# Sparse attention: VectorE ranks two units in turn, and the ring of score buffers grows from five to eight

### What does this kernel compute?

```python
scores = einsum('bhqd,bhkd->bhqk', q, k) / sqrt(hd)        # b=4, h=16, s=1024, hd=16
vals, idx = top_k(scores, 16)
sparse = zeros_like(scores).at[rows, idx].set(vals)
attn = softmax(sparse, axis=-1)
out = einsum('bhqk,bhkd->bhqd', attn, v)
```

### What was edited?

The ring `R` goes from 5 to 8 slots, and `cut` gets two slots. The steps of TensorE and ScalarE that follow the mask run two ticks later. On VectorE the old step `next_largest` is split: `without` strikes out the first eight of unit k, and `threshold` takes the second eight one tick later, after the first `MAX8` of the next unit. The maximum of a dense unit moves into `threshold`, and the mask has lag 2 instead of 1.

```diff
-        R, RT = 5, 10
+        R, RT = 8, 10
-        cut = s.sb("cut", [P, SEQ])
+        cut = s.sb("cut", [P, 2, SEQ])
+        def order(k):
+            return (k // BLKU * GROUP + k % BLKU) % 2
 # TensorE
-            long_ticks(e, BATCH, ROUNDS, U, [(0, scores), (5, turn), (8, outputs1), (7, outputs0), (9, turn_back)])
+            long_ticks(e, BATCH, ROUNDS, U, [(0, scores), (7, turn), (10, outputs1), (9, outputs0), (11, turn_back)])
 # ScalarE
-            long_ticks(e, BATCH, ROUNDS, U, [(0, copy), (4, exp), (5, copy_turned), (8, outputs_out), (12, store)])
+            long_ticks(e, BATCH, ROUNDS, U, [(0, copy), (6, exp), (7, copy_turned), (10, outputs_out), (14, store)])
 # VectorE
-            def largest(bi, r, u, phase):
+            def first_eight(bi, r, u, phase):
+                if dense(u):
+                    return
                 n, z = unit(bi, r, u), u % R
                 e.wait_ge(copied, n + 1 + 2)
                 e.sem_inc(passed, 1)
-                if dense(u):
-                    e.reduce_max(m8[:, z, 0:1], sb[:, z, :], AX_X).then_inc(thr_ok, 1)
-                else:
-                    e.max(m8[:, z, 0:8], sb[:, z, :]).then_inc(dve, 1)
+                e.max(m8[:, z, 0:8], sb[:, z, :]).then_inc(dve, 1)
...
-            def next_largest(bi, r, u, phase):
+            def without(bi, r, u, phase):
                 if dense(u):
                     return
-                n, sn, z = unit(bi, r, u), sparse_no(bi, r, u), u % R
+                sn, z = sparse_no(bi, r, u), u % R
                 e.wait_ge(dve, 2 * sn + 1)
                 e.sem_inc(passed, 1)
-                e.match_replace(cut[:], m8[:, z, 0:8], sb[:, z, :], NEG).then_inc(dve, 1)
-
                 e.tensor_scalar(negm[:, z:z + 1], m8[:, z, 0:1], 0.0, -1.0, ALU.max, ALU.mult)
-                e.wait_ge(dve, 2 * sn + 2)
-                e.sem_inc(passed, 1)
-                e.max(m8[:, z, 8:16], cut[:]).then_inc(thr_ok, 1)
+                e.match_replace(cut[:, order(u), :], m8[:, z, 0:8], sb[:, z, :], NEG).then_inc(dve, 1)
+
+            def threshold(bi, r, u, phase):
+                n, z = unit(bi, r, u), u % R
+                if dense(u):
+                    e.wait_ge(copied, n + 1 + 2)
+                    e.sem_inc(passed, 1)
+                    e.reduce_max(m8[:, z, 0:1], sb[:, z, :], AX_X).then_inc(thr_ok, 1)
+                else:
+                    e.wait_ge(dve, 2 * sparse_no(bi, r, u) + 2)
+                    e.sem_inc(passed, 1)
+                    e.max(m8[:, z, 8:16], cut[:, order(u), :]).then_inc(thr_ok, 1)
...
-            long_ticks(e, BATCH, ROUNDS, U, [(0, largest), (1, mask), (9, divide), (0, next_largest)])
+            long_ticks(e, BATCH, ROUNDS, U, [(0, first_eight), (2, mask), (1, threshold), (11, divide), (0, without)])
```

### What did one profiled run look like?

How to read it: one execution, slowest core, us unless ns; L and a number is a source line. 1 busy time by engine, 2 the same in 40 slices (tenths; PEclk the granted TensorE clock), 3 DMA queues, 4 the chain that set the end, 5 groups by cost and what they waited for, 6 DMA issues and landing times. The chain is left out here.

```text
span 3850.1 us, 79576 instructions
## 1 busy us (share of the span) xinstructions
PE 3127.5 (81%) x22688; PEld 2109.2 (55%) x22689; DVE 2927.7 (76%) x5231; ACT 2406.8 (63%) x4175; POOL 2512.0 (65%) x1418
## 2 busy tenths in 40 slices
PE   7848878788778888788888888786989956699899
PEld 4525545455555555455555555455767744588566
DVE  4449999999999999999999999993643345455444
ACT  3338878888888888888888888883424423122211
POOL 1248988898888898888888888892630046710121
PEclk9968888888888888988888888886999978899999
DMA  4470100140100141000051010003532256522332
GB/s 133 170 137 21 36 22 23 45 82 24 37 21 24 36 77 37 26 32 21 24 92 34 24 37 20 25 20 130 188 97 83 82 182 200 178 78 67 119 126 87
DMA packets 233436, 278.78 MB, mean 72 GB/s; under 512 B 28756, under 2 KB 198740, under 8 KB 232788
## 3 DMA queue, kind: packets, MB, share of 16 engines
q1 hardware_dynamic: 196770, 207.36, 19.0%
q0 software_dynamic: 16384, 48.25, 3.7%
q10 hardware_dynamic: 19890, 18.44, 1.5%
HBM read 136.10 MB, written 137.89 MB: 71 GB/s over the span
## 5 line engine op out<-in xcount | busy, mean ns | idle before, releaser
L803 POOL TENSOR_SCALAR at_w<-at_sb,at_m 128x784 f32<-128x784 f32 x512 | 1148.3, 2243 | 250.5 <-DVE at_m L763 215.4
L621 PE MATMUL at_pT<-ident,at_w 128*128 128x128 f32 x5120 | 852.1, 319 | 309.8 <-ACT at_wT L704 278.5
L621 PEld LDWEIGHTS at_pT<-ident,at_w 128*128 128x128 f32 x5120 | 678.2, 163 | 721.7 <-ACT at_wT L704 496.0
L806 POOL TENSOR_TENSOR at_w<-at_w,at_sb 128x784 f32<-128x784 f32 x512 | 949.6, 1855 | 42.7
L684 ACT ACTIVATE at_sb<-at_pS 128x1024 f32<-128x1024 f32 x640 | 669.1, 1046 | 362.6 <-PE at_pS L609 201.6
L704 ACT ACTIVATE at_wT<-at_pT 128x512 f32<-128x512 f32 x1280 | 705.7, 617 | 7.5 <-PE at_pT L621 7.1
L763 DVE MAX8 at_m<-at_cut 128x8 f32<-128x1024 f32 x512 | 628.6, 1228 | 46.3
L740 DVE MAX8 at_m<-at_sb 128x8 f32<-128x1024 f32 x512 | 620.1, 1211 | 53.4 <-ACT at_sb L684 35.3
L694 ACT ACTIVATE at_w<-at_w,at_negm 128x1024 f32<-128x1024 f32 x512 | 596.4, 1165 | 46.2 <-POOL at_w L806 43.3
L758 DVE MATCH_REPLACE8 at_cut<-at_m,at_sb 128x1024 f32<-128x1024 f32 x512 | 618.2, 1207 | 1.9 <-issue 1.8
L611 PE MATMUL at_pS<-at_k,at_q 96*128 96x512 bf16 x1024 | 350.2, 428 | 67.3 <-issue 38.0
(11 more groups left out here) (269 smaller groups left out, 3939.6 us busy)
## 6 DMA issues: line engine op xcount, KB each, us to landing
scr_xs<-at_zero SPq DMA_DIRECT2D x28, 1408.0 KB, 6.1
e_xb<-scr_xs SPq DMA_DIRECT2D x144, 128.0 KB, 2.0
scr_ys<-e_yb SPq DMA_DIRECT2D x144, 128.0 KB, 1.7
at_q<-scr_qP SPq DMA_DIRECT2D x96, 128.0 KB, 4.9
at_k<-scr_kP SPq DMA_DIRECT2D x96, 128.0 KB, 7.4
scr_o<-at_o ACTq DMA_DIRECT2D x64, 128.0 KB, 1.8
rt_o<-scr_o SPq DMA_DIRECT2D x16, 512.0 KB, 5.1
e_raw<-in_e_w POOLq DMA_DIRECT2D x16, 512.0 KB, 4.8
```

Source lines behind the costliest of these rows:

```text
L621: m = e.transpose(pT[:, j, (c % 4) * P:(c % 4 + 1) * P], w[:, u % R, c * P:(c + 1) * P], ident[:])
L803: e.tensor_scalar(w[:, z, CUT:], sb[:, z, CUT:], m8[:, z, TOPK - 1:TOPK], None, ALU.is_ge).then_inc(pmask, 1)
L806: e.tensor_tensor(w[:, z, CUT:], w[:, z, CUT:], sb[:, z, CUT:], ALU.mult).then_inc(pmask, 1)
```

### What were the times without the change?

| What | Value |
|---|---|
| Time, median of 3 runs (lowest to highest) | 3839.17 us (3838.69 to 3844.82) |
| Time of the profiled execution | 3851.86 us |
| Span of the profiled execution | 3850.1 us |
| VectorE busy over the span | 2927.7 us (76%) |
| TensorE busy over the span | 3127.5 us (81%) |
| GpSimd busy over the span | 2512.0 us (65%) |
| ScalarE busy over the span | 2406.8 us (63%) |

### What was predicted before the run?

VectorE was taken to set the pace in the attention stage, GpSimd next. Removing the wait takes off 92 us, about 9 come back for filling, draining and GpSimd's lag: 3756 us, 8 chances in 10 between 3735 and 3797.

### Faster or slower?

About level: a run takes 0.21% more time than it did.

The changed kernel takes 3851.47 us (median of 12 runs, 3845.87 to 3855.21) beside 3841.6 us before (12 runs, 3838.69 to 3848.03). The ratio is 1.0021, with a 95% interval from 1.0013 to 1.0028: slightly slower, where 3756 us was forecast. In the two profiled executions the spans are 3848.3 and 3850.1 us, so the profile doesn't show the 0.2%, and where it comes from stays open; the profiled execution of the kernel before, 3851.86 us, lay above all twelve of its timed runs. The question is where the forecast gain of some 90 us went.

What follows compares the result with a forecast made beforehand.

Steps and rivals of the forecast that it cites:

- the forecast gain of some 90 us: VectorE in the attention stage: up to 0.18 us saved at each of 512 second MAX8s, 92 us in all.
- The wait: VectorE's second MAX8 needs the finished MATCH_REPLACE8; the negation between them was to cost 0.05 us instead of 0.23.
- The change removes no VectorE work: VectorE in the attention stage: the change only removes a wait on VectorE's own result, up to 92 us.
- the ring: Larger ring for later exponential and transposes: gives slack, should cost only a few us of filling and draining.
- All of it lies on the path: Attention stage: the whole VectorE saving, up to 92 us, was to shorten the kernel.
- GpSimd as the next limit at 16.7 us per group: Attention stage: GpSimd at 4.17 us per sparse unit still fits under VectorE's 17.7 us group, 1 us to spare.
- take off 0.7: VectorE's group of four sparse and one dense unit was to fall from 18.4 to about 17.7 us.
- its operations were to stretch by 12% in the worst case: GpSimd's group takes 18.7 us when VectorE runs without gaps: some 35 us more, 3874 us; slower by over 0.2%: 0.07.

### Why was the prediction wrong?

**The wait was named rightly, and it went.** The prediction said that VectorE's second MAX8 waits for the strike-out right ahead of it, and that the negation between them would cost 0.05 us instead of 0.23. It costs 0.05. Added up over the attention stage, from each start on VectorE to the next, the negation of the sparse units falls from 119 to 28 us: 91 us, as forecast. The negation of the dense units, which the sum left out, gave another 26 us (46 to 20).

**The step that failed first: "The change removes no VectorE work", taken to mean that all other instructions keep their time.** The sum priced the negation and put what the mask costs at its new place at nothing. But the order moved the mask too. VectorE's mask reads the scores as two SBUF tensors, and when it falls into the wrong part of GpSimd's mask it waits there. In the changed kernel two of the four masks of a group do: 844 and 1017 ns on average, where they took 504 and 528. The mask's group went from 484 to 690 ns and from 242 to 346 us, 104 us more; counted from start to start over the whole stage, 235 became 313 us. That is the main cause of the measured outcome: of the 117 us that the order gained at the negations, the moved mask spent 78. Another 36 went into the time from a second MAX8 to VectorE's next start, where it now idles more, and the stage ended only 4.5 us shorter (2376.8 beside 2381.3 us). Three runs bear it out. With the eight-slot ring and the later steps of TensorE and ScalarE alone, and VectorE's old order, the kernel took 3842.64 us beside 3844.14 and masks of 491 ns, so the ring is no cause. With a stand-in for the mask that reads one data tensor, the instruction took 0.38 to 0.40 us at whatever point of GpSimd's work it fell, and the kernel 3822.38 us, 29 us less than the changed one. With the two late masks moved to other places in the same order of steps, nothing left out, masks took 494 ns and the kernel 3806.21 us, 0.9907 of before (0.9886 to 0.9928) and 45 us less than the changed one. So doing away with the long masks brought 29 and 45 us; the rest of the forecast 92 didn't come even then, for the second reason below.

The Trainium skill has this port: its page "SBUF — State Buffer", section "Who interferes with whom", says that a VectorE instruction with two SBUF inputs contends with a GpSimd instruction that reads SBUF, and one with a single input outside the two-port modes does not. This case's trace agrees: 1017 ns against 392. The same page of the Trainium skill, section "Summary: rules for kernel authors", says that the second to issue is blocked until the first ends. Here the measurement decides otherwise for one of the two: behind the TENSOR_TENSOR a mask does wait until it ends, but masks of 0.45 us ran 1.7 us into a TENSOR_SCALAR of 2.24 us. Both are spans as the profile gives them, which on GpSimd are rough.

**The step that failed second: "All of it lies on the path", with GpSimd as the next limit at 16.7 us per group.** The sum gave TensorE and ScalarE no price. With the two long masks moved away, only about half of the gain came. With half of the ranking left out, VectorE idled 424 us ahead of its first MAX8 and the kernel still took 3815.16 us, 30 us below the kernel before, though GpSimd was idle at times too. The masks were longer still in that run (871 ns on average), but ScalarE waited for VectorE's mask only once, for 0.9 us. TensorE and ScalarE serve each other in turn: ScalarE's copy waits for scores, which stand in TensorE's list behind the output matmuls, and TensorE's transposes wait for ScalarE to empty PSUM. In that run ScalarE waited 303 us for scores and TensorE 334 us for emptied transposes. From VectorE's first to its last instruction of the stage passed 2348.6 us, 2348.6 / 128 = 18.35 us per group, beside 2381.3 / 128 = 18.60 before; with the masks moved it was 2335.4 / 128 = 18.25. So the pace that was left lay only some 0.25 to 0.35 us below VectorE's old one, where the prediction wanted to take off 0.7. Halving TensorE's output matmuls as well brought 3712.09 us: TensorE's work was on the path. ScalarE's part in it is read from the waits and was not tested by a run of its own.

The prediction read the busy shares (ScalarE 335 and TensorE 329 of 400 us) as room, but two engines that wait for each other can set the pace with neither of them busy all the time. The kernel before showed the pair already, in the waits of 300 to 2600 us (us in total, times, longest): TensorE waited 270 us for ScalarE and ScalarE 266 us for scores (lines L609 and L611).

```profile
PE at_pT L621 <- ACT at_wT L704: 270.4, 295, 2.7
ACT at_sb L684 <- PE at_pS L609: 176.2, 56, 5.0
ACT at_sb L684 <- PE at_pS L611: 89.7, 126, 3.2
```

TensorE's steps also change with its clock, which the sum left out. In the changed kernel an output step of 32 matmuls took 1.08 us (median of 192) at a granted clock of 1.0, the 2.4 GHz level, and 1.94 us (median of 18) at 0.5, the 1.2 GHz level, where the clock stood for 28% of the stretch from 300 to 2550 us. What that costs the pair no run isolates.

**The risk was named in the wrong place.** The prediction saw VectorE and GpSimd in each other's way, but on GpSimd's side: its operations were to stretch by 12% in the worst case. They went from 2243 to 2279 and from 1855 to 1875 ns, under 2%; VectorE's mask stretched by 43%. The chances, 0.88 for faster, counted neither this collision nor the pair of TensorE and ScalarE.

**What stays open.** The 0.2% by which the changed kernel is slower in the timed runs does not show in the profiled executions. Why the kernel with the one-input stand-in, with less VectorE time than the one with moved masks, was 16 us slower isn't settled either. The record points at TensorE's granted clock, as a mean over the whole span: the stand-in's one run at 0.882 took 3809.66 us, beside 3811.57 of the moved masks at 0.881, and its three others, at 0.877 and 0.878, took 3822.3 to 3822.94. With half of the ranking left out, too, a run at 0.889 took 3795.42 us and one at 0.878 3821.85. Whether the clock is the cause there, or follows from the pace, no run shows.

### What carries over to other kernels?

When instructions change places on one engine, price each of them at its new place against what the other engines do at that moment, also those that weren't the aim: a two-input VectorE instruction beside a busy GpSimd is one to place on purpose. Before a gain on the busiest engine is put on the path, look at which engines wait for each other in turn: their waits can add up to a pace that no busy share shows. Leaving out half of the busiest engine's work shows in one run whether such a pace lies right behind it.

### What did the runs show of the hardware?

- A VectorE instruction with two SBUF inputs (240 columns) takes 0.45 us late in GpSimd's TENSOR_SCALAR. Started 0.33 us into that operation it takes 0.84 (the changed kernel), and the wait shrinks with a later start (the kernel before): 550 ns on average when started 0.60 to 0.65 us in, 502 from 0.65 to 0.70, and 450 from 0.70 us on. Only the first 0.7 us of this operation, recorded with 2.24 us, hold it up.
- Started within GpSimd's TENSOR_TENSOR (two inputs, 1.86 us), it ends about 0.26 us after that operation's end (0.26 to 0.33 in the 122 cases of the changed kernel), and takes up to 2.0 us.
- An instruction with one data input and the same 240 columns took 0.38 to 0.40 us in all 501 cases (the kernel with the one-input stand-in).
- Two VectorE instructions that don't depend on each other start 0.08 us before the earlier one's recorded end (in the changed kernel a MAX8 of 1.21 us is followed after 1.13); one that waits for an earlier one started 0.15 us after that one's recorded end (in the kernel before, the strike-out of 1410.11 + 1.21 = 1411.32 us, the MAX8 at 1411.47).
